# A graph network's first stage: loading, table store and index tables as one program, with four blocks of rows fetched in it in place of seven

## The edit

`prepare` is gone as a program of its own: its loads, its sums and its small fills are put into the tables' program, now `prepare_tables`. The sources and destinations are loaded ahead of x; the destinations in their column form and the edge weights come last. In VectorE's order the two sums stand behind the part that reads the destinations. GpSimd fetches four blocks there (16 transfers) once the table is stored; the others are fetched in `front_edges`, where a wait is left out for the first of them, since their semaphore slot hasn't been used.

```diff
+EARLY = 4
...
-        def prepare():
...
-        def front_tables(f):
+        def prepare_tables(f):
...
                     @block.sync
                     def _(sp):
+                        sp.dma_start(src_i[:, :], srccol).then_inc(src_in, 16)
                         sp.dma_start(dst_t[:, :, :].rearrange("n t e -> n (t e)"), dstflat[1:EP + 1].rearrange("(n q) -> n q", q=TF * P)).then_inc(dst_in, 16)
+                        for half, x_ready in zip(parts, x_in):
+                            sp.dma_start(x_now[:, half, :], xp.rearrange("(j p) f -> p j f", p=P)[:, half, :]).then_inc(x_ready, 16)
+                        for half, sum_ready in zip(parts, summed):
+                            sp.wait_ge(sum_ready, 1)
+                            sp.dma_start(tab[0].rearrange("(j p) f -> p j f", p=P)[:, half, :], xb[:, half, :]).then_inc(table_out, 16)
+                        sp.dma_start(wm[:, W_1:, :], wmat[:, W_1:, :]).then_inc(late_loaded, 16)
+                        sp.dma_start(wr[:, :, :], wrow).then_inc(late_loaded, 16)
+                        sp.dma_start(w_col[:, :], wcol).then_inc(late_loaded, 16)
+                        sp.dma_start(wm[:, W_E, :], wmat[:, W_E, :]).then_inc(others_in, 16)
+                        sp.dma_start(dst_i[:, :], dstcol).then_inc(others_in, 16)
                         sp.wait_ge(cut, 1)
                         sp.dma_start(src_flat.rearrange("(n q) -> n q", q=TF * P), src_t[:, :, :].rearrange("n t e -> n (t e)")).then_inc(cut_out, 16)
                         sp.wait_ge(cut_out, 16)
+                        sp.wait_ge(others_in, 32)
+                        sp.wait_ge(zero_out, 16)
...
                     @block.gpsimd
...
-                        for n in range(SB):
+                        pool.wait_ge(table_out, 32)
+                        for n in range(EARLY):
                             fetch(pool, f, n)
...
                     @block.vector
...
+                        dve.memset(zero[:, :], 0.0).then_inc(zeroed, 1)
...
+                        dve.wait_ge(src_in, 16)
                         after(dve.tensor_copy(src_f[:, :], src_i[:, :]), "src_f")
                         dve.wait_ge(dst_in, 16)
...
                         after(dve.tensor_copy(dst_f[:, :, :], dst_t[:, :, :]))
+                        dve.wait_ge(gain_in, 16)
+                        dve.tensor_scalar(one_eps[:, :], g_in[:, 1:2], 1.0, -0.5, ALU.add, ALU.mult).then_inc(eps_made, 1)
+                        dve.wait_ge(bias_in, 16)
+                        for half, x_ready, sum_ready in zip(parts, x_in, summed):
+                            dve.wait_ge(x_ready, 16)
+                            dve.tensor_tensor(xb[:, half, :], x_now[:, half, :],
+                                              bc[:, B_EB:B_EB + 1, :].broadcast_to([P, half.stop - half.start, D]), ALU.add).then_inc(sum_ready, 1)
                         product("node_ends")
...
-                        for n in range(SB, NF):
+                        for n in range(EARLY, NF):
                             if n >= RB:
                                 pool.wait_ge(released, n - RB + 1)
-                            pool.wait_ge(f.fetched_in[n % SB], n // SB * 16 * TF)
+                            if n >= SB:
+                                pool.wait_ge(f.fetched_in[n % SB], n // SB * 16 * TF)
...
         stages = [
-            prepare,
             front,
```

More of the change, by code:

```diff
@@ L271, in front @@
                 f.fetched_in = [nc.alloc_semaphore(f"fr_fetched_in{s}") for s in range(SB)]
-                front_tables(f)
+                prepare_tables(f)
                 end_stage()
@@ L327, in front_tables @@
                 biased = sem("ft_biased")
+                x_in, summed = ([sem(f"ft_{k}{h}") for h in range(2)] for k in ("x_in", "summed"))
+                src_in, bias_in, gain_in, made, based = (sem(f"ft_{k}") for k in "src_in bias_in gain_in made based".split())
+                table_out, others_in, zeroed, zero_out, eps_made = (sem(f"ft_{k}") for k in "table_out others_in zeroed zero_out eps_made".split())
+                parts = [slice(0, NT // 2), slice(NT // 2, NT)]
+                zero = tmp("zero", [P, RW])
+                xb = st.enter_context(nc.sbuf_tensor("ft_xb", [P, NT, D], F32))
                 dst_in, counted, dv, pe_s = sem("ft_dst_in"), sem("ft_counted"), sem("ft_dve"), sem("ft_pe")
@@ L336, in _ @@
                         sp.wait_ge(cut_out, 16)
+                        sp.wait_ge(others_in, 32)
+                        sp.wait_ge(zero_out, 16)
                     @block.gpsimd
                     def _(pool):
+                        pool.memset(ones[:, :], 1.0).then_inc(made, 1)
+                        pool.wait_ge(made, 1)
+                        pool.affine_select(out=ident[:, :], in_=ones[:, :], compare_op=ALU.is_equal, fill=0.0,
+                                           base=0, pattern=[[-1, P]], channel_multiplier=1).then_inc(made, 1)
+                        pool.iota(iota[:, :], [[1, P]], base=0, channel_multiplier=0,
+                                  allow_small_or_imprecise_dtypes=True)
+                        pool.iota(iota_hi[:, :], [[1, NT]], base=0, channel_multiplier=0,
+                                  allow_small_or_imprecise_dtypes=True)
+                        pool.memset(eps5[:, :], 1e-5)
+                        pool.affine_select(out=tri[:, :], in_=ones[:, :], compare_op=ALU.is_ge, fill=0.0,
+                                           base=0, pattern=[[1, P]], channel_multiplier=-1)
                         pool.iota(count[:, :], [[1, ITEMS + 1]], base=0, channel_multiplier=0,
@@ L350, in _ @@
                     def _(act):
+                        act.dma_start(bc[:, :, :], wbc.partition_broadcast(P)).then_inc(bias_in, 16)
+                        act.dma_start(g_in[:, :], gvec).then_inc(gain_in, 16)
+                        act.wait_ge(zeroed, 1)
+                        act.dma_start(sums_att[EP:EP + P, :], zero[:, :]).then_inc(zero_out, 16)
+                        act.wait_ge(made, 2)
                         nc.scalar.activation(ones_h[:, :], ones[:, :], ACT.Copy).then_inc(halved, 1)
+                        act.wait_ge(x_in[0], 16)
+                        act.wait_ge(x_in[1], 16)
+                        act.wait_ge(eps_made, 1)
                         nc.scalar.activation(acc[:, :, 0:D], x_now[:, :, :], ACT.Copy, scale=one_eps[:, :])
@@ L377, in product @@
                             dve.wait_ge(pe_s, pe_at[name])
+                        dve.memset(zero[:, :], 0.0).then_inc(zeroed, 1)
+                        dve.memset(deg_in[:, :], 0.0)
+                        dve.memset(deg_out[:, :], 0.0)
+                        dve.memset(bounds[:, :], -1)
+                        dve.memset(last_of[:, :], -1)
+                        dve.wait_ge(src_in, 16)
                         after(dve.tensor_copy(src_f[:, :], src_i[:, :]), "src_f")
@@ L463, in _ @@
                     def _(pe):
+                        pe.wait_ge(made, 2)
                         pe.wait_ge(dv, at["src_f"])
```

## The computation

```python
def _L0_gnn_ref(nodes, edges, globals_g, W_e_k, W_e_b, eps, W1, b1, W2, b2, senders, receivers):
    sent = nodes[senders]                       # one row of 128 floats for each edge
    e = mish(sent + edges @ W_e_k + W_e_b)
    agg = jax.ops.segment_sum(e, receivers, num_segments=n)
    h = (1.0 + eps) * nodes + agg
    h = jnp.concatenate([h, g], axis=-1)
    return jax.nn.relu(h @ W1 + b1) @ W2 + b2
...
x = _layernorm(x + _L0_gnn_ref(...))            # then _L1, _L2 and _L3 in the same way
```

## Baseline

| | before |
|---|---|
| runs, us | 1681.94, 1678.70, 1681.79 (median 1681.79) |
| profiled execution, us | 1680.88 |
| its span, us | 1679.2 |
| mean granted clock of TensorE, share of full speed | 0.784 |
| busy, us: PE / PEld / DVE / ACT / POOL | 956.3 / 777.3 / 1229.6 / 744.1 / 1030.4 |
| 0 to 19.00 us: busy PE / DVE / ACT / POOL | 0.00 / 4.11 / 0.01 / 1.32 |
| 19.00 to 59.60 us: the same | 20.54 / 25.84 / 6.09 / 28.68 |
| 59.60 to 280.00 us: the same | 151.79 / 209.64 / 161.38 / 169.87 |

### Profiler output for the unedited kernel

The page is one execution under the profiler, slowest core; times in us unless marked ns, Lnnn a source line. Parts: engine busy times, 40 slices in busy tenths (PEclk is TensorE's granted clock), DMA queues, the critical chain, the costliest instruction groups (busy, mean ns, idle before and its releaser), DMA issues. The chain is left out here.

```text
span 1679.2 us, 25499 instructions
## 1 busy us (share of the span) xinstructions
PE 956.3 (57%) x6058; PEld 777.3 (46%) x6058; DVE 1229.6 (73%) x3576; ACT 744.1 (44%) x1613; POOL 1030.4 (61%) x1170
## 2 busy tenths in 40 slices
PE   3467776799999779999899996400000000000086
PEld 2234344688878678998899993200000000000064
DVE  4899997678878655397643116589988999889876
ACT  1277777689888337453367436400000000000034
POOL 4677776677777022446574432577777777777453
PEclk9798898999999999999899997755555555555555
DMA  6244444699975045464453632577777777777311
GB/s 185 83 149 147 148 135 146 214 301 303 304 255 150 20 152 203 173 202 156 161 196 134 215 137 68 159 206 240 224 215 227 221 219 219 227 228 215 126 47 35
DMA packets 108893, 300.02 MB, mean 179 GB/s; under 512 B 22562, under 2 KB 40054, under 8 KB 108637
## 3 DMA queue, kind: packets, MB, share of 16 engines
q1 hardware_dynamic: 49004, 139.91, 26.1%
q0 software_dynamic: 33440, 80.96, 16.7%
q10 hardware_dynamic: 26320, 77.63, 12.6%
HBM read 209.66 MB, written 88.76 MB: 178 GB/s over the span
## 5 line engine op out<-in xcount | busy, mean ns | idle before, releaser
L281 POOL DMA_INDIRECT fr_ring<-table,src_i x392 | 386.3, 985 | 134.6 <-issue 117.7
L1665 POOL DMA_INDIRECT e_kv<-kv_table,src_i x392 | 373.5, 953 | 119.7 <-issue 119.7
L1888 PE MATMUL n_ps<-ident,n_mm 128*8 128x128 f32 x1 | 0.4, 376 | 520.0 <-DVE n_mm L1993 520.0
L922 POOL CAST ly_af<-ly_au 128x640 fp32r<-128x640 uint16 x240 | 163.0, 725 | 131.2 <-DVE ly_part L1327 61.9
L1888 PEld LDWEIGHTS n_ps<-ident,n_mm 128*8 128x8 f32 x1 | 0.1, 83 | 520.7 <-DVE n_mm L1993 520.7
L603 PE MATMUL fe_ps<-fe_space 128*128 128x400 bf16 x591 | 152.7, 405 | 74.6 <-DVE fe_space L694 55.3
L694 DVE TENSOR_SCALAR fe_space<-fe_space,fr_key 128x400 bf16<-128x400 f16 x591 | 163.1, 342 | 3.3 <-PE fe_ps L603 2.8
L988 PE MATMUL ly_ps<-ly_af,ly_x_high 128*128 128x256 f32 (+1 forms) x650 | 161.2, 289 | 2.4 <-POOL ly_af L922 2.4
L988 PE MATMUL ly_ps<-ly_af,ly_x_low 128*128 128x256 f32 (+1 forms) x650 | 157.6, 284 | 0.0
L1687 ACT ACTIVATE e_ps_m<-e_dif 128x56 f32<-128x56 f32 x56 | 12.4, 221 | 325.9 <-DVE e_dif L1777 325.9
L603 PEld LDWEIGHTS fe_ps<-fe_space 128*128 128x128 bf16 x591 | 86.3, 146 | 140.9 <-issue 110.9
(11 more groups left out here) (406 smaller groups left out, 2638.2 us busy)
## 6 DMA issues: line engine op xcount, KB each, us to landing
ly_au<-edge_counts SPq DMA_DIRECT2D x88, 800.0 KB, 4.5
sums_att<-e_row ACTq DMA_DIRECT2D x56, 532.0 KB, 5.6
q_starts<-fe_space SPq DMA_DIRECT2D x56, 476.0 KB
e_qs<-q_starts SPq DMA_DIRECT2D x56, 476.0 KB, 4.4
fe_edge<-in_edgesT ACTq DMA_DIRECT2D x98, 256.0 KB
edge_counts<-fe_space ACTq DMA_DIRECT2D x25, 800.0 KB, 3.6
fr_ring<-table,src_i POOLq DMA_INDIRECT x392
e_kv<-kv_table,src_i POOLq DMA_INDIRECT x392, 3.6
```

The source lines that it names most:

```text
L281: pool.indirect_dma_start(f.ring[:, n % RB, t, 0:D], None, tab[0][:, :], bass.IndirectOffsetOnAxis(ap=src_i[:, at:at + 1].bitcast(U32), ax ...
L922: part_in = pool.tensor_copy(counts_of(m)[:, a:a + NS, :], au[at_load(m) % AS][:, a:a + NS, :])
L1665: pool.indirect_dma_start(kv[n % KS][:, t, :], None, kv_table[:, :], bass.IndirectOffsetOnAxis(ap=src_i[:, at:at + 1].bitcast(U32), axis=0 ...
```

## Expected

VectorE was taken to bound the kernel where the change acts: tables end at 43.8 us, plus 3.3 starts the count build at 47.1, 12.5 us earlier, passed on whole; 1669.3 us, between 1664.5 and 1674 us 8 times in 10.

## On the chip

Faster: a run takes 1.1% less time than it did.

The changed kernel took 1662.43 us (median of 4 runs, 1660.71 to 1663.31) against 1681.87 us (4 runs); the ratio is 0.9894, 95% interval 0.9882 to 0.9907. The forecast's range had begun at 1664.5 us.

The account below looks back on a forecast made before the run.

Parts of the forecast that it names:

- 29.3 us for the rest of the tables: VectorE's table chain after 27.07 us in the old kernel, carried over unchanged from 14.5 us, ending the tables at 43.8.
- what ends the program: End of the tables' program: VectorE's chain sets it; GpSimd, with sixteen fetches for twenty-eight, is done by 38 us.
- the 3.3 us from the chain's end to the next program: Step from the tables' end to the count build, taken as the same as before: 43.8 to 47.1 us.
- the forecast's start: Start of the count build, behind the merged program: 47.1 us.
- The ring took the missing lead: GpSimd has twelve fewer fetches done at 47 us, 15 us of work; its 11.80 us idle at the full ring absorbs it.
- The reserve at the end: Gap between GpSimd's last fetch and TensorE taking up the last block: some 14 us of 16.5 stay.
- the forecast's 12.5 us: How much earlier the count build starts, a gain that passes whole to the stage's end.
- The forecast of the other side: Merged program: queued loads delay destinations or bias products, it ends no earlier than 56 us, giving 1686 us; slower: chance 0.03.

Follow-up runs that it names:

- the kernel with three blocks and the low parts first: Changed kernel with three blocks fetched in the merged program and VectorE copying the low parts out of PSUM before packing the steering words: ratio 0.9880, 1659.01 us.

## Afterwards

### Why the prediction was right in its direction and wrong in its size

The main cause of the gain: the program that builds the edge counts starts at 44.25 us in place of 59.64, and what stands behind it takes as long as before, within a scatter of 4 us. With the start put off to 59.7 us in the changed kernel, by idle fills in VectorE's chain and nothing else, the time of before came back (ratio 1.0005). With seven blocks fetched early again, which put the start at 59.8 us, it did too (0.9999).

**Where the 15.4 us come from.** Three parts, by the starts of three executions. With four blocks instead of seven as the only edit to the old kernel, the count build started at 56.5 us: 3.1 us, and the kernel took 0.9980 of its time. With the programs merged, but VectorE's two sums still ahead of its work on the destinations, it started at 49.0: 7.5 us more. The sums behind that work made it 44.25: 4.7 us more. The middle part is the joint: against the old kernel with four blocks, VectorE's work on the indices begins 4.2 us earlier (14.73 against 18.92 us) and its first part is 4.3 us shorter, mostly because the destinations are there and a wait of 3.56 us for them is gone; 1 us is lost again further on.

**The term that was too large: 29.3 us for the rest of the tables.** The forecast moved the start of the count build by 12.5 us, and it moved by 15.4. It had the sums end at 14.5 us, and they ended at 14.66. Then it carried over the 29.3 us that VectorE's chain had taken from there, and that term was too large by 3.6 us (25.7 us were measured): in it stood a wait of 3.58 us for TensorE's products on the tile ends. They now run from 9.3 to 14.9 us, under the sums. The chain ended at 40.25 us and not at 43.8. When the products were held until the sums were done, the wait came back (5.10 us), and the count build started 2.4 us later.

**The step whose reason failed: what ends the program.** The forecast said that VectorE's chain ended the old program and that GpSimd's fetches ended "about as late" and would be covered by four blocks, done by 38 us; it took the 3.3 us from the chain's end to the next program as a fixed price. GpSimd ended both programs. The next one starts 1.1 us after VectorE's last row if GpSimd is done early, but 3.1 to 3.65 us after the row of GpSimd's last fetch ends. In the old kernel VectorE's chain ended at 56.35 us and the fetch's row at 55.99: the fetch was the earlier row and still the later event, by which the next program started at 59.64 and not near 57.4 (worked out from 56.35 and 1.1). In the changed kernel the first fetch waited for the table's store until 20.52 us, not 17.5, so the last ended at 41.15. This error and the one before pull against each other: the forecast's start was 47.1 us, the chain alone would have given 41.3 (worked out from 40.25 and 1.1), and the fetches held it at 44.25. With three blocks instead of four the count build started at 39.9 and 41.5 us.

**The ring took the missing lead, as forecast.** The old GpSimd stood for 11.80 us at a full ring; the changed one never waits there above 0.3 us. The reserve at the end, the time between the last fetch's row and the last block's use, had been forecast at 14 us; it was 7.8 us in one execution of the changed kernel and 14.4 in the other, so no single profile sizes it. With two blocks fetched early TensorE waited 1.9 us for rows, with none 9.3 us, and that kernel took 12 us more than with three.

**The time left the range by scatter on top.** The median of the first 4 runs is 6.9 us below the forecast: 2.9 us are the start of the count build (44.25 against 47.1 us), 4 lie behind it and are put down to scatter. The first medians differ by 19.4 us, where the start moved by 15.4. In a second series the changed kernel took 1665.67 us (6 runs), with a ratio of 0.9909, or 15.3 us, and the kernel before 1679.83 us (15 runs). That would have lain in the range of 1664.5 to 1674, so that the first time fell outside it was partly luck. That the forecast's 12.5 us were 2.9 too few is read from the start of the count build, at 44.25 and 44.4 us in the two profiled executions; the interval of the second series, 12.3 to 18.3 us, doesn't tell them apart.

Behind the start of the count build the profiled executions took between 1615.9 and 1619.6 us, whatever had been changed in front of them, except without any block. In the old kernel with four blocks GpSimd's idle time is gone too and they took 1619.0 us, so the extra 4 us aren't that. Two executions of the changed kernel took up the first message block within 0.04 us of each other, and one left the front stage 4.4 us later (592.8 against 588.4 us): between these two it arose in the messages and their sums. What sets it is open.

**The forecast of the other side** (loads queued together hold up the destinations or the bias products) came true in one part that cost nothing: TensorE stood for 6.01 us waiting for the last of the late weights before its bias products. But these began at 24.65 us, 9.8 us earlier than before, and VectorE never waited for them or for what TensorE did behind them until its last product, which had to wait for VectorE itself. The destinations were there by 7.2 us.

Three blocks start the count build earlier than four (39.9 and 41.5 us against 44.2 and 44.4); that the kernel is faster by it isn't shown, with ratios of 0.9892 and 0.9875 against 0.9894 and 0.9909 and intervals that overlap.

### What to carry to other kernels

Before a stretch of rows is moved as one piece, take the waits out of it: a wait inside belongs to another engine, and new work in front may hide it. At the end of a program, compare when the engines let go, not when their last rows end; here the next program came 3.1 to 3.65 us behind GpSimd's last indirect transfer and 1.1 us behind VectorE's last row. A prefetch that is cut is paid for somewhere: find the idle time that takes it, and see how much of it is left. Here three blocks fetched early were as good as four, and with two TensorE waited for the first time, for 1.9 us.

### What the runs showed of the hardware

The end of a program costs more behind an indirect transfer of GpSimd than behind VectorE: 3.1 us (41.15 to 44.25) to 3.65 us (55.99 to 59.64), against 1.07 to 1.12 us. The data of such a transfer are used 2.6 us after its row ends (547.67 to 550.29), so landing plus a joint of 1.1 us would come to 3.7 us, a little over what was measured; that sum is argued, not shown. Nor is 3.1 us a fixed price: in the kernel with three blocks and the low parts first the next program came 2.93 us behind the last fetch's row (36.27 to 39.20), with VectorE's last row 1.1 us before it, so at most 2.93 us were needed there.

Small VectorE operations on a few rows took longer beside indirect fetches: 21 of them in a row took 8.22 and 8.23 us in two kernels in which GpSimd was idle, and 8.55 to 9.08 us in the others, with its fetches beside all or part of them. Why is open.

A product of eight matmuls near the end of the tables took 1.18 us in one execution, after 2.16 us in which TensorE was idle, and 2.15 us in another of the same code, after 3.24 us idle; the granted clock was 1.00 over 36 to 37 us in the one and 0.50 over 36 to 39 us in the other, the upper and the lower of its two levels (2.4 and 1.2 GHz). VectorE waited for that product, so the count build started at 39.9 and at 41.5 us: one profile isn't enough for a difference of 1 us in such a stretch.
